# Softmax operands in SBUF, maxima ahead of the combination, gate product from PSUM and a later FFN in a fused attention and gated-FFN kernel

**Trace summary.** The page is one execution under the profiler, slowest core; times in us unless marked ns, Lnnn a source line. Parts: engine busy times, 40 slices in busy tenths (PEclk is TensorE's granted clock), DMA queues, the critical chain, the costliest instruction groups (busy, mean ns, idle before and its releaser), DMA issues. The chain is left out here.

```text
span 1752.6 us, 28521 instructions
## 1 busy us (share of the span) xinstructions
PE 1538.7 (88%) x9137; PEld 899.8 (51%) x9153; DVE 1196.0 (68%) x3177; ACT 885.8 (51%) x2542; POOL 662.4 (38%) x1161
## 2 busy tenths in 40 slices
PE   2666588999989988999889988999989989899898
PEld 1343355555555555545555555545555546555554
DVE  4467777776777677776677667775777767675682
ACT  4563356535663456535664356634564356533561
POOL 2103542345324443344424443244424443243433
PEclk7778799999999999999999999999999999999999
DMA  7401334333342334333352334324342333422433
GB/s 250 140 4 27 64 67 82 61 88 70 50 91 55 84 73 82 64 78 72 55 87 57 84 73 79 68 46 100 55 85 54 95 63 65 80 54 67 64 76 73
DMA packets 385353, 130.63 MB, mean 75 GB/s; under 512 B 366354, under 2 KB 366900, under 8 KB 385204
## 3 DMA queue, kind: packets, MB, share of 16 engines
q1 hardware_dynamic: 385204, 128.81, 35.4%
HBM read 31.74 MB, written 8.39 MB: 23 GB/s over the span
## 5 line engine op out<-in xcount | busy, mean ns | idle before, releaser
L690 ACT ACTIVATE ph<-ps,small 128x128 f16<-128x128 f32 (+3 forms) x256 | 134.4, 525 | 395.0 <-DVE ps L981 394.4
L1168 POOL TENSOR_SCALAR norm<-psum_l,small 128x1 f32<-128x1 f32 x256 | 88.4, 345 | 584.9 <-ACT pp L681 584.9
L970 DVE CUSTOM_DVE_ANT_0 ps<-ps,mask,ssc 128x384 f32<-128x384 f32 (+3 forms) x512 | 279.7, 551 | 35.9 <-PE ps L547 35.4
L490 PE MATMUL ps<-xT,wqkv 128*128 128x512 f16 x768 | 297.6, 387 | 6.8 <-DVE qkv L940 6.4
L491 PE MATMUL ps<-xT,wqkv 128*128 128x512 f16 x768 | 296.4, 386 | 0.0
L492 PE MATMUL ps<-xT,wqkv 128*128 128x512 f16 x768 | 295.5, 385 | 0.0
L940 DVE SCALAR_TENSOR_TENSOR qkv<-ps,bsc,qkv 128x512 f16<-128x512 f32 x192 | 143.3, 750 | 187.0 <-ACT qkv L658 187.0
L490 PE MATMUL ps<-qkv,pT 128*128 128x256 f16 x640 | 179.6, 281 | 74.3 <-DMA pT<-ph 73.5
L545 PE MATMUL ps<-qkv 128*128 128x384 f16 (+3 forms) x512 | 155.2, 309 | 56.5 <-DVE ph L987 53.6
L490 PE MATMUL ps<-wout,heads 128*128 128x512 f16 x512 | 194.1, 379 | 0.5 <-DVE small L956 0.5
L491 PE MATMUL ps<-wout,heads 128*128 128x512 f16 x512 | 194.0, 379 | 0.0
(11 more groups left out here) (147 smaller groups left out, 3146.9 us busy)
## 6 DMA issues: line engine op xcount, KB each, us to landing
xin<-in_L_attn_hidden_states SPq DMA_DIRECT2D x8, 1024.0 KB, 5.8
xres<-in_L_attn_hidden_states SPq DMA_DIRECT2D x32, 256.0 KB, 2.8
out_x<-res SPq DMA_DIRECT2D x32, 256.0 KB, 2.4
qkv<-in_L_attn_Wqkv_w SPq DMA_DIRECT2D x8, 512.0 KB, 7.3
heads<-in_L_attn_Wqkv_w SPq DMA_DIRECT2D x8, 512.0 KB, 10.7
pT<-ph SPq DMA_TRANSPOSE x256, 2.7
heads<-on SPq DMA_TRANSPOSE x256, 2.5
qkv<-in_L_attn_out_w SPq DMA_DIRECT2D x4, 512.0 KB, 5.6
```

Source lines behind the costliest of these rows:

```text
L490: mm(out, ah, bh, start=start and j == 0, stop=False)
L690: run(ph[:, n % PH, 0:w], sc_ps[u][:, 1, 0:w], ACT.Copy, scale=sigma).then_inc(ph_hi, 1)
L970: nc.vector.tensor_tensor_reduce(sc, sc, mask[:, S - w:S], ssc[:, c:c + 1], BIG, ALU.add, ALU.min, ebias[:, u, m:m + 1]).then_inc(max_done, 1)
```

**Timings so far.**

- median of 3 runs: 1753.76 us
- profiled execution: 1754.4 us, its span 1752.6 us
- TensorE (PE): 1538.7 us busy, 88% of the span, mean granted clock 0.952
- VectorE (DVE): 1196.0 us, 68%
- ScalarE (ACT): 885.8 us, 51%
- GpSimd (POOL): 662.4 us, 38%
- moved by DMA: 130.63 MB, mean 75 GB/s
- exponentials (L681): 256 of each map, mean 527 ns for one
- high half (L690, ACT), low half (L987, DVE): mean 525 and 551 ns

**Computes.**

```python
def attn_map(qi, ki):                      # causal softmax(qi @ ki.T * D ** -0.5)
    ...
p = attn_map(q[..., 0], k[..., 0]) - lam * attn_map(q[..., 1], k[..., 1])
o = p @ v                                  # [B, 8 heads, 512, 256]
o = o * rsqrt(mean(o * o) + EPS) * subln_w * (1.0 - LAMBDA_INIT)
s = o.reshape(B, S, 2048) @ out_w.T + out_b
g = silu(quant4(xn) @ quant4(ffn_w).T + ffn_bias)
x = x + s * g                              # x: (8, 512, 512) float32
```

**Patch.**

- The exponentials are written to SBUF (`pp` gets three slices; it had one). The combination and the high and low halves read and write there, and the scores' PSUM banks are free once both exponentials are done: `scores(n)` waits for `exp_done` of step n - 2 where it waited for `ph_lo`.
- VectorE takes both maxima of step n + 2 on either side of the combination of step n + 1 (after the output fill where there is one). ScalarE's first exponential moves ahead of `p_hi`.
- The reciprocal and the coefficient are computed by GpSimd (a power of -1 and one product) instead of VectorE.
- FFN fills move from steps 10 to 13 to steps 22 to 25. The bias is added in place in PSUM, tanh reads PSUM and writes `gate`, and VectorE multiplies from PSUM (`gating`, before on GpSimd in two operations); only then is the bank free.
- Group 2's value projections go from steps 15 and 16 to steps 14 and 15. The value bias is loaded for one group at a time, and its scale is applied as it is added. The halves of the next input (`xh`) lie in `gate`, ScalarE's unused square output in PSUM.

```diff
-PH = 4 - AHEAD
+PH = 2
...
 X_STEP = 5
-FFN_STEP = 10
...
-        at = (None, PROJ_AT, PROJ_AT[:6] + (7, 8), (0, 1, 1, 2, 3, 3, 4, 5))[g]
+        at = (None, PROJ_AT, PROJ_AT, (0, 1, 1, 2, 3, 3, 4, 5))[g]
         for s, (kind, j) in zip(at, PROJ):
...
-        steps[FFN_STEP + k].append(("ffn", 0, k))
     if has_next:
         last = 3 * STEPS
...
+    for k in range(NT):
+        steps[FFN_STEP + k].append(("ffn", 0, k))
     return steps
...
 PROLOGUE = [(kind, 0, j) for kind, j in PROJ]
-X_SPLIT = {15: 0, 17: 1, 18: 2, 19: 3}
+X_SPLIT = {14: 0, 16: 1, 18: 2, 19: 3}
...
-        pp = sb("pp", [P, S], F32)
+        pp = sb("pp", [P, 3, S], F32)
         ph = sb("ph", [P, PH, 2 * S], F16)
         pT = sb("pT", [P, AHEAD, 2 * NT, P], F16)
         on = sb("on", [P, 2, 2, 2, P], F16)
-        junk = sb("junk", [P, E], BF16)
...
         xres = sb("xres", [P, HID], F32)
-        ident = sb("ident", [P, P], F32)
         mask = sb("mask", [P, S], BF16)
-        vbias = sb("vbias", [P, G, E], F32)
+        vbias = sb("vbias", [P, 2, E], F32)
+        vscale = sb("vscale", [P, G], F32)
         obias = sb("obias", [P, HID], F32)
         fbias = sb("fbias", [P, HID], F32)
         bnat = v32[0:34, 0, 0:P]
-        lam4, lam2 = pp, v32[:, 1, :]
+        lam4, lam2 = pp[:, 0, :], v32[:, 1, :]
         t2 = v32[:].rearrange("p a e -> p (a e)")
         aqT = [t[:].bitcast(BF16)[:, u * HID:(u + 1) * HID].rearrange("p (a t) -> p a t", a=NC)
                for t in (xres, res) for u in range(2)]
-        xh = [t[:].bitcast(F16).rearrange("p (s h) -> p s h", s=2) for t in (res, xres)]
...
         ld_bias = sem("ld_bias")
...
-            sp.dma_start(vbias[:].rearrange("p g e -> p (g e)"),
-                         bqkv_d[VC * P:CH].partition_broadcast(P)).then_inc(ld_bias, 16)
+
+            def load_v(t):
+
+                g = t % G
+                if t >= 2:
+                    sp.wait_ge(fill_free, fill_of("v", (t - 2) // G, (t - 2) % G, 1) + 1)
+                sp.dma_start(vbias[:, t % 2, :], bqkv_d[VC * P + g * E:VC * P + (g + 1) * E].partition_broadcast(P))\
+                  .then_inc(ld_vb[t % 2], 16)
+
+            load_v(0)
...
+                if n and s % STEPS == 0 and n // STEPS + 1 < G * B:
+                    load_v(n // STEPS + 1)
...
-                    sp.wait_ge(xT_done[1], 16 * (b + 1))
                     residual(b - 1, 0)
...
-                if b == B - 1 and s == LAST_STEP:
+                if b == B - 1 and s == FFN_STEP + 3:
+                    sp.wait_ge(fill_done, fill_of("ffn", b, 0, 1) + 1)
                     residual(b, 0)
-                for k in {FFN_STEP - 1: (0, 1), FFN_STEP: (2, 3)}.get(s, ()):
+                for k in {10: (0, 1), 11: (2, 3)}.get(s, ()):
...
-                wait(pe, ph_lo, n - 1)
+                wait(pe, exp_done, 2 * n - 2)
...
-                    act.wait_ge(fill_free, n + 1)
-                    wait(act, gate_done, f.gate)
-                    wait(act, v_lo, f.v)
-                    run(t2, gate[:, j, :], ACT.Tanh, scale=0.5).then_inc(tanh_done, 1)
-
-            def exps(n):
+                    act.wait_ge(biased, f.gate + 1)
+                    wait(act, gated, f.gate - NT + 1)
+                    if f.gate // NT + 1 < B:
+                        act.wait_ge(xT_done[j], 16 * (f.gate // NT + 2))
+                    run(gate[:, j, :], bank, ACT.Tanh, scale=0.5).then_inc(tanh_done, 1)
+
+            def exps(n, m):
                 u, w = n % 2, place(n)[3]
-
-                wait(act, eps_done, n - 5)
-                for a, m in enumerate((1, 0)):
-                    act.wait_ge(max_done, 2 * n + a + 1)
-                    sc = sc_ps[u][:, m, 0:w]
-                    if m == 0:
-
-                        wait(act, comb_done, n)
-                    run(sc if m else pp[:, 0:w], sc, ACT.Exp, bias=ebias[:, u, m:m + 1], scale=-1.0,
-                        accum_out=psum_l[:, n % 6, m:m + 1]).then_inc(exp_done, 1)
+                if m:
+                    wait(act, eps_done, n - 5)
+                    wait(act, ph_lo, n - 1)
+                else:
+                    wait(act, comb_done, n)
+                act.wait_ge(max_done, 2 * n + 2 - m)
+                out = pp[:, 1 + u, 0:w] if m else pp[:, 0, 0:w]
+                run(out, sc_ps[u][:, m, 0:w], ACT.Exp, bias=ebias[:, u, m:m + 1], scale=-1.0,
+                    accum_out=psum_l[:, n % 6, m:m + 1]).then_inc(exp_done, 1)
             def p_hi(n):
...
-                run(ph[:, n % PH, 0:w], sc_ps[u][:, 1, 0:w], ACT.Copy, scale=sigma).then_inc(ph_hi, 1)
+                run(ph[:, n % PH, 0:w], pp[:, 1 + u, 0:w], ACT.Copy, scale=sigma).then_inc(ph_hi, 1)
             def square_o(n):
                 act.wait_ge(pv_done, n + 1)
-                run(junk[:], o_ps[n % 2], ACT.Square, scale=SQ_SCALE, accum_out=sumsq[:, n % 2:n % 2 + 1])\
+                run(junk[n % 2], o_ps[n % 2], ACT.Square, scale=SQ_SCALE, accum_out=sumsq[:, n % 2:n % 2 + 1])\
                     .then_inc(sq_done, 1)
...
+                if n + AHEAD < NSTEPS and not late:
+                    exps(n + AHEAD, 1)
                 if n + AHEAD - 1 < NSTEPS:
                     p_hi(n + AHEAD - 1)
                 if late:
                     square_o(n - 1)
+                    if n + AHEAD < NSTEPS:
+                        exps(n + AHEAD, 1)
                 if n:
                     normalised(n - 1)
                 if n + AHEAD < NSTEPS:
-                    exps(n + AHEAD)
+                    exps(n + AHEAD, 0)
                 for f in PLAN[n]:
                     fill(f)
...
-                    wait(dve, gate_done, f.ffn)
-                    tt(v32[:], bank.rearrange("p (a e) -> p a e", a=2),
-                       vbias[:, g, :].unsqueeze(1).broadcast_to([P, 2, E]), ALU.add).then_inc(fill_free, 1)
+                    t = f.v // 2
+                    dve.wait_ge(ld_vb[t % 2], 16 * (t // 2 + 1))
+                    stt(out=v32[:], in0=vbias[:, t % 2, :].unsqueeze(1).broadcast_to([P, 2, E]), scalar=vscale[:, g:g + 1],
+                        in1=bank.rearrange("p (a e) -> p a e", a=2), op0=ALU.mult, op1=ALU.add).then_inc(fill_free, 1)
                 elif kind == "ffn":
                     dve.wait_ge(fill_done, n + 1)
-
-                    wait(dve, gated, f.gate - NT + 1)
-                    tt(gate[:, j, :], bank, fbias[:], ALU.add).then_inc(fill_free, 1)
+                    tt(bank, bank, fbias[:], ALU.add).then_inc(biased, 1)
                 elif kind == "last" and LAST_PIECES[j][g][1] < OC:
                     dve.wait_ge(fill_done, n + 1)
@@ -960,6 +978,12 @@
                     stt(out=res[:], in0=bank, scalar=cout, in1=obias[:], op0=ALU.mult, op1=ALU.add)\
                         .then_inc(fill_free, 1)
+
+            def gating(f):
+
+                dve.wait_ge(tanh_done, f.gate + 1)
+                stt(out=gate[:, f.j, :], in0=gate[:, f.j, :], scalar=1.0, in1=fbank[f.bank], op0=ALU.add, op1=ALU.mult)\
+                    .then_inc(fill_free, 1)
             def maxima(n, m):
...
-                l1, l2 = psum_l[:, n % 6, 0:1], psum_l[:, n % 6, 1:2]
-                dve.wait_ge(exp_done, 2 * n + 2)
-                nc.vector.reciprocal(recip[:], l2).then_inc(recip_done, 1)
-                dve.wait_ge(recip_done, n + 1)
-                ts(coef[:, u:u + 1], l1, recip[:], neglam, ALU.mult, ALU.mult).then_inc(coef_done, 1)
                 dve.wait_ge(coef_done, n + 1)
-                stt(out=sc_ps[u][:, 1, 0:w], in0=sc_ps[u][:, 1, 0:w], scalar=coef[:, u:u + 1], in1=pp[:, 0:w],
+                stt(out=pp[:, 1 + u, 0:w], in0=pp[:, 1 + u, 0:w], scalar=coef[:, u:u + 1], in1=pp[:, 0, 0:w],
                     op0=ALU.mult, op1=ALU.add).then_inc(comb_done, 1)
             def p_lo(n):
                 u, w = n % 2, place(n)[3]
                 dve.wait_ge(ph_hi, n + 1)
-                stt(out=ph[:, n % PH, w:2 * w], in0=sc_ps[u][:, 1, 0:w], scalar=sigma, in1=ph[:, n % PH, 0:w],
+                stt(out=ph[:, n % PH, w:2 * w], in0=pp[:, 1 + u, 0:w], scalar=sigma, in1=ph[:, n % PH, 0:w],
                     op0=ALU.mult, op1=ALU.subtract).then_inc(ph_lo, 1)
...
+                if n + AHEAD < NSTEPS and not late:
+                    maxima(n + AHEAD, 1)
                 if n + AHEAD - 1 < NSTEPS:
                     combine(n + AHEAD - 1)
                 if n + AHEAD < NSTEPS and not late:
-                    maxima(n + AHEAD, 1)
+                    maxima(n + AHEAD, 0)
                 if n + AHEAD - 1 < NSTEPS:
                     p_lo(n + AHEAD - 1)
                 for f in late:
                     fill(f)
-                if n + AHEAD < NSTEPS:
-                    if late:
-                        maxima(n + AHEAD, 1)
+                if n + AHEAD < NSTEPS and late:
+                    maxima(n + AHEAD, 1)
                     maxima(n + AHEAD, 0)
+                for f in PLAN[n - 1] if n else ():
+                    if f.kind == "ffn":
+                        gating(f)
```

(60 more changed lines are left out.)

**Forecast.** TensorE was taken to bound the main loop, its waiting winnable: nearly all of 53.6 us less 15, about 15 of 73.5 us, and about 14 us from the clock, 68 us in all, giving 1686 us, range 1650 to 1730 us.

**After the run.** The edit saved 3.8% of the run time.

The kernel after takes 1686.51 us, the median of 4 runs (1685.28 to 1688.89), against 1753.68 us for the kernel before beside it: a ratio of 0.9619, with a 95% interval of 0.9601 to 0.9637. That is 67 us, or 3.8%, faster.

The account below looks back on a forecast made before the run.

Parts of the forecast that it names:

- its main term: Scores in the main loop no longer wait for the low half: nearly all of 53.6 us goes, less 15 us.
- the scores' wait: TensorE's wait for the low half before scores: nearly all of 53.6 us goes, 15 us turning into another wait.
- Where the time lies: Main loop: TensorE bounds it, and its waiting can be won, about 13 us idle in a 210 us batch item.
- the transposed probabilities: TensorE's wait for them before multiplying by the values: about 15 of 73.5 us go; steps 21 and 22 partly stay.
- The coefficient: Reciprocal and coefficient leave VectorE, 0.15 + 0.27 us in 256 steps, 108 us; GpSimd has an iteration of slack.
- The empty step 14: Around step 14 TensorE idles 2.9 us; a projection placed there fills one of the emptiest steps.
- The FFN's new place: Steps 22 and 23, with 3.1 us of TensorE idle time around them, get an FFN fill that fills them.
- The way to the other side: FFN fills hold their bank longer: 2.5 us for each of 32, 80 us, giving 1766 us; slower: 0.07.
- The clock: Around step 14 a granted clock of 0.83 costs 1.7 us; eight times that, about 14 us, come back.

**Why the prediction was right in its total and wrong in its main term.**

The main cause of the 67 us is that the loop through VectorE and ScalarE, from one combination of the two softmax maps to the next, got shorter. With the loop's order, its coefficient and the scores' wait put back, and all else left as changed, the kernel took 1739.0 us, 52 us more than the 1686.5 us of the kernel after. From step 13 to step 14 of item 4, one combination followed the other after 6.77 us before, 5.68 us with those three parts put back, and 4.22 us after. TensorE's own work in a step with one projection takes between 3.6 and 4.9 us, so the loop hardly sets the pace there any more. The other 15 us came from the rest of the change together (FFN, placement of fills, operands in SBUF).

- **Where the time lies: right.** The prediction took TensorE as the limit and its idle time in the main loop as what could be won, 13 us in 210 us. Its idle time fell by 39.9 us. In the ten steps of an item in which TensorE had no idle time before (0 to 9), nothing changed: 82.43 us in both.
- **The step that was mis-sized: the scores' wait.** The prediction gave 39 of its 68 us (53.6 less 15) to removing the wait of scores for the low half of two steps earlier. Put back alone, this wait cost 12 us (1699.9 us). The row of 53.6 us was real, but 38.0 us of it lay in the first batch item, and not "about 8 us in each". There most of it turned into other waits: waiting for the transposed probabilities rose from 9.1 to 26.4 us in this item, and 12.5 us for the low half of a head's output were new. In the seven other items the row was only 14.9 us, about 2 us in each; there, with a short loop, the low half is mostly in time (0.9 us of waiting in each with this wait put back). A wait's total is what its removal can give at most, not what it gives.
- **What the prediction did not price: the order.** It did not price the moves of the maxima and the first exponential ahead at all. Undone alone, they cost 22 us (1712.2 us), some of which may be GpSimd's: VectorE then waited 53.9 us for the coefficient, which comes too late for the old order. The moves take an exponential and its row sum, 0.65 + 0.20 us, out of the loop. ScalarE's waiting for the combination shows it, 394.4 us before, 125.9 us after, 365.2 us with the old order.
- **The coefficient: named, not sized.** The prediction listed 0.15 + 0.27 us in each of 256 steps, 108 us of VectorE's time, and gave them no place in the sum. With reciprocal and coefficient back on VectorE, the kernel took 1708.7 us, 19 us more than after. Not every step paid for it, then; those that go at the pace of the loop are the likely ones. GpSimd has slack for it, as the prediction said, but only with the new order: VectorE waited for the coefficient 3 times, 1.2 us in all.
- **The empty step 14: half right.** The prediction saw 2.9 us of idle time there and a projection that would cover it. In the kernel after this holds: with the two value projections back at steps 15 and 16 it took 1713.3 us, 25 us more. But the same move alone in the kernel before made it 15 us slower (1769.5 us). There the step without a fill was, as the waits suggest, the one in which VectorE and ScalarE caught up. Both the shorter loop and the FFN's leaving of the steps ahead are likely to have made the room: with the old loop, but the FFN moved, steps 14 to 16 took 14.5 us, against 18.9 us with the fill moved alone and 12.9 us after.
- **The FFN's new place: nothing covered there, which the prediction did not see.** It expected that FFN fills at steps 22 and 23 would cover idle time. Steps 22 to 25 take 3.4 us longer than before (18.02 and 21.44 us), the full 3.45 us of the FFN's matmuls, and TensorE idles 5.8 us in them, where it idled 5.5 us. It still waits for the probabilities: 3.27 us at step 22 of item 4, where their transpose was issued at 1032.23 us and used at 1037.13 us, while the transposes of the next input ran too; the profile has the DMA engines' share at 1.12 in that step. In the step behind it TensorE was busy throughout, 5.52 us, but at a granted clock of 0.69. What the move gave, it gave at the old place: in steps 10 to 13, tanh and bias were part of the loop (0.63 and 0.68 us at step 13), and those steps got 4.0 us shorter, a little more than the matmuls that left. With the old loop, the FFN's move and the operands in SBUF together were worth some 30 us (1769.5 us with the fill in step 14 alone, 1739.0 us with all this beside it); the move by itself was not tried.
- **The way to the other side: rightly named, far too high.** The prediction priced the FFN's long hold on its bank at 80 us if each of 32 fills waited 2.5 us. TensorE waited 12 times, 11.9 us in all; in the last item three waits of 1.83, 2.25 and 2.28 us took part of what steps 10 to 16 had gained there, and that item gained nothing (219.3 and 219.4 us).
- **The clock: right in place, the size open.** The prediction took 1.7 us from ten microseconds at a granted clock of 0.83, and 14 us in all. But TensorE was busy for only 7.09 us of these ten, so its own row gives 1.2 us, and under 10 us for eight items. TensorE's busy time for the same matmuls fell by more, 29.1 us: 4.1 us in the prologue, 6.5 in item 0, 19.1 in items 1 to 6, -0.6 in the last. How much of it is time saved no run isolates. It is at step 15, which has one projection in both kernels and where TensorE never idles: 5.45 us before at a clock of 0.78, 4.26 us after at 1.00 (means of items 1 to 6), 1.2 us in each item. At step 14 of item 4 the granted clock was 0.83 before, with 3.41 us of TensorE idle in the 6.3 us of the step, and 1.00 after, with 0.85 us idle. In the prologue the granted clock was 0.76 before and 0.88 after; the three other kernels with the old order of combination and maxima showed 0.75 to 0.77 there, those with the new order and the coefficient, the wait or the fills put back 0.87 and 0.88. The change touches only the last steps of the prologue, and whether and why the clock in it follows the order stays open.

The total came out within 1 us of the forecast because a term that was 27 us too high (39 against 12) stood beside two that were missing (22 and 19 us), and because the rest of the change, with the loop left as it was, gave 15 us (1754.8 against 1739.0 us) where the prediction claimed 29 (15 from the transposed probabilities, 14 from the clock). The single terms are rough, since the mixed kernels have costs of their own. The total is luck in the sum, not a proof of its terms.

How the wait should have been read fits the Trainium skill, "Perfetto Trace Analysis", section "Optimization Strategy": find the gaps of the engine that should be busy, then make the dependencies behind them "start sooner, or complete faster". The traces here agree, and the order (start sooner, 22 us) and the coefficient (complete faster, 19 us) each gave more than the removed wait itself (12 us), though both numbers hold side effects of the mixed kernels.

**What to carry to other kernels.**

Before pricing a wait, follow the loop behind it through every engine until it closes, and compare its period with the bounding engine's work per step; what shortens the loop counts, whether it removes an instruction, or only moves it beside another. Ask also where in the run a wait lies: a total that comes mostly from one stage cannot be spread over all. An idle slot of the bounding engine may be the slack of the engines that feed it: fill it once they have room, not before. Price parts of a change with the others in place, since the same edit was worth 25 us in one kernel and cost 15 us in the other.

**What the hardware showed that was not expected.**

With both inputs in SBUF the combination got slower on average, and scattered. By width and kernel, first before (one input in PSUM), then after:

```profile
L981 DVE SCALAR_TENSOR_TENSOR ps<-ps,coef,pp 128x128 f32<-128x128 f32 x64 | 23.0, 359 | 2.3
```

```profile
L1000 DVE SCALAR_TENSOR_TENSOR pp<-pp,coef 128x128 f32<-128x128 f32 x64 | 28.9, 452 | 0.9 <-POOL coef L1184 0.9
```

Before, every one of the 64 took 0.36 us, also the 53 that ran while GpSimd was busy. After, the 9 that ran with GpSimd idle took 0.35 us each, and the 55 beside a GpSimd instruction had a mean of 0.47 us and took up to 1.25 us. One of them in the timeline of the kernel after, and GpSimd's product of output and gate, also in SBUF:

```profile
380.10 1.27 POOL L1173 TENSOR_TENSOR res<-res,gate 128x512 f32<-128x512 f32 x1
```

```profile
380.48 1.04 DVE L1000 SCALAR_TENSOR_TENSOR pp<-pp,coef 128x128 f32<-128x128 f32 x1
```

The combination began inside GpSimd's instruction and ended at 381.52 us, 0.15 us after that one's end at 381.37 us. It goes the other way, too: the power L1196, 0.55 us as a rule, took 1.08 us where it started just after a combination had begun.

```profile
993.57 0.75 DVE L1000 SCALAR_TENSOR_TENSOR pp<-pp,coef 128x512 f32<-128x512 f32 x1
993.64 1.08 POOL L1196 TENSOR_TENSOR norm<-var,small 128x1 f32<-128x1 f32 x1
```

This is what the Trainium skill says in "SBUF — State Buffer", section "Who interferes with whom": a VectorE instruction with two SBUF inputs contends with a GpSimd instruction that reads SBUF, and the order of issue decides which of them is held up. The traces agree in both directions, and so does the kernel before, where the combination had one input in PSUM and was never slowed. How far the later one is held up differs: the combination above ended only 0.15 us after GpSimd's instruction, and it needs 0.35 us alone.

How much it matters depends on when the two meet, and that moves with every change of the order. In the kernel after, 23 of the 256 combinations took over 0.1 us more than one beside an idle GpSimd, 10.6 us in all; all of them lay beside a GpSimd operation of 512 columns. With the old order put back it was 21 of them and 21.5 us, and with the coefficient back on VectorE 45 of them and 34.3 us:

```profile
L1005 DVE SCALAR_TENSOR_TENSOR pp<-pp,coef 128x128 f32<-128x128 f32 x64 | 36.9, 576 | 2.3
```

There the combination's mean at 128 columns was 0.576 us, against 0.452 us after. So part of the 19 us that the coefficient was worth, and of the 22 us of the order, may be this meeting, and not the instructions themselves; the runs do not split it. And SBUF alone gave the combination hardly any speed: 0.35 us against 0.36 us at 128 columns, 0.75 against 0.76 us at 512.
